# Two head pieces fetched in halves, three small VectorE jobs moved to the second row group, and a final store split in two

## The edit

Pieces 3 and 4 of the first group are fetched as two transfers of 512 KB each, one for each of the piece's two tiles, with a semaphore of their own, and split and multiplied half by half. The x of piece 4 is fetched after piece 3 and not before it, and the scalar t and the weight after piece 5 and not after piece 3. The forms of piece 3, and their two parts, are made in the second group, from the x rows that are loaded again for its residual, and the weight's low part in the second group too. The last two row tiles are stored by two transfers and not by one.

```diff
--- before.py
+++ after.py
@@ -28,17 +28,22 @@
 SIDE = {A11: 0, A12: 0, A21: 1, A22: 1}
 TILE = {A11: 0, A21: 0, A12: 1, A22: 1}
 BY_TILE = (A11, A21, A12, A22)
+OF_TILE = (slice(A11, A21 + 1, 2), slice(A22, A12 + 1, 2))
 
 
 SA, SB, SC = range(3)
 F4, F5, F6, F7 = range(4)
-FORMED = (3, 5, 7, 9, 11, 13)
-SEVEN = ((9, 11, 13), FORMED, FORMED, (3, 5, 7, 9, 11))
+SEVEN = ((9, 11, 13), (3, 5, 7, 9, 11, 13), (3, 5, 7, 9, 11, 13), (3, 5, 7, 9, 11))
+
+
+FORMED = (5, 7, 9, 11, 13, 3)
+LATE = FORMED[-1]
 
 RAW = 3
 SLOTS = 4
 STAGE = 4
 HEAD = 3
+HALVED = (3, 4)
 Z_AT = 1
 SUM_AT = 3
 STATS_AT = 4
@@ -69,6 +74,8 @@
                 sums[q, k] = n_sums
             elif q == 0 and k < HEAD:
                 n_slot, n_hi, n_lo = n_slot + 1, n_hi + BLOCKS, n_lo + BLOCKS
+            elif q == 0 and k in HALVED:
+                n_slot, n_hi, n_lo = n_slot + 1, n_hi + 2, n_lo + 2
             elif q == PAIRS - 1 and k > LAST:
                 n_slot, n_hi, n_lo = n_slot + 1, n_hi + 1, n_lo + 2
             else:
@@ -87,7 +94,7 @@
 
 def landing(n):
 
-    return n // RAW + (0 if n % RAW < HEAD else 1)
+    return len([m for m in range(n % RAW, n + 1, RAW) if m >= HEAD and m not in HALVED])
 
 
 SEVENS = [(q, k) for q in range(PAIRS) for k in SEVEN[q]]
@@ -145,6 +152,7 @@
 
         adj_landed = [sem(f"adj_landed{s}") for s in range(RAW)]
         head_landed = [[sem(f"head_landed{k}_{b}") for b in range(BLOCKS)] for k in range(HEAD)]
+        half_landed = {k: [sem(f"half_landed{k}_{i}") for i in range(PIECE)] for k in HALVED}
         x_landed = [sem(f"x_landed{s}") for s in range(STAGE)]
         first_x_landed = sem("first_x_landed")
         xt_landed = sem("xt_landed")
@@ -198,7 +206,7 @@
         last_rough_made = sem("last_rough_made")
         last_std_made = sem("last_std_made")
         last_rstd_made = sem("last_rstd_made")
-        last_stored = [sem(f"last_stored{n}") for n in range(2)]
+        last_stored = [sem(f"last_stored{n}") for n in range(3)]
 
         out_v = out.rearrange("(p i) f -> p (i f)", i=TILES)
         x_v = x.rearrange("p (i f) -> p i f", i=TILES)
@@ -233,7 +241,7 @@
                 n = q * PIECES + k
                 if q == 0 and 0 < k < HEAD:
                     load_x(k)
-                if q == 0 and HEAD - 1 <= k < PIECES - 1:
+                if q == 0 and HEAD - 1 <= k < PIECES - 1 and k != HEAD:
                     load_x(k + 1)
                 if q == 0 and k < HEAD:
                     for b in BY_TILE:
@@ -241,12 +249,19 @@
                     return
                 if n >= RAW:
                     sp.wait_ge(lo_made, LO[divmod(n - RAW, PIECES)])
+                if q == 0 and k in HALVED:
+                    for i, blocks in enumerate(OF_TILE):
+                        sp.dma_start(adj_raw[:, n % RAW, blocks, :],
+                                     adjt[0, k, :, blocks, :]).then_inc(half_landed[k][i], 16)
+                    if k == HEAD:
+                        load_x(HEAD + 1)
+                    return
                 sp.dma_start(adj_raw[:, n % RAW, :, :], adjt[q, k, :, :, :]).then_inc(adj_landed[n % RAW], 16)
 
             for q in range(PAIRS):
                 for k in range(PIECES):
                     load(q, k)
-                    if q == 0 and k == HEAD:
+                    if q == 0 and k == HEAD + 2:
                         sp.dma_start(t_col[:, :], t.rearrange("(a b) -> a b", a=1)
                                      .broadcast_to((P, 1))).then_inc(t_landed, 16)
                         sp.dma_start(w_raw[:, :].rearrange("p (h f) -> p h f", h=HALVES),
@@ -281,6 +296,15 @@
                             nc.scalar.activation(x_hi[:, 1, :], rows_x[:, 1, :], ACT.Copy).then_inc(x_hi_made, 1)
                     return
 
+                if q == 0 and k in HALVED:
+                    if s >= SLOTS:
+                        act.wait_ge(used, s - SLOTS + 1)
+                    for i, blocks in enumerate(OF_TILE):
+                        act.wait_ge(half_landed[k][i], 16)
+                        nc.scalar.activation(adj_hi[:, s % SLOTS, blocks, :], adj_raw[:, n % RAW, blocks, :],
+                                             ACT.Copy).then_inc(hi_made, 1)
+                    return
+
                 act.wait_ge(adj_landed[n % RAW], landing(n) * 16)
                 if s >= SLOTS:
                     act.wait_ge(used, s - SLOTS + 1)
@@ -356,8 +380,10 @@
                         high(q, LAST + 1)
                     if q == 0 and HEAD - 1 <= k < PIECES - 1:
                         x_high(k + 1)
-                        if k + 1 in FORMED:
+                        if k + 1 in FORMED and k + 1 != LATE:
                             f_high(k + 1)
+                    if q == 1 and k + 1 == LATE:
+                        f_high(LATE)
                     if k == SEVEN[q][-1] + DRAIN:
                         keep_p1(q)
                     if k == SCALE_AT:
@@ -398,11 +424,12 @@
             act.wait_ge(last_moments_made, 2)
             nc.scalar.activation(last_half_std[:, :], last_moments[:, :, 1], ACT.Sqrt, bias=quarter_eps[:, 0:1],
                                  scale=0.25).then_inc(last_half_std_made, 1)
-            act.wait_ge(last_norm_made, 4)
-            act.dma_start(out_v[:, (row + 6) * C:(row + 8) * C],
-                          rows_x[:, 6:8, :].rearrange("p r f -> p (r f)")).then_inc(last_stored[1], 16)
+            for i in range(2):
+                act.wait_ge(last_norm_made, 3 + i)
+                act.dma_start(out_v[:, (row + 6 + i) * C:(row + 7 + i) * C],
+                              rows_x[:, 6 + i, :]).then_inc(last_stored[1 + i], 16)
             act.wait_ge(stored, (PAIRS - 1) * 16)
-            for n in range(2):
+            for n in range(3):
                 act.wait_ge(last_stored[n], 16)
 
         @block.vector
@@ -446,6 +473,13 @@
                     return
 
                 s = s % SLOTS
+                if q == 0 and k in HALVED:
+                    for i, blocks in enumerate(OF_TILE):
+                        dve.wait_ge(hi_made, HI[q, k] - 1 + i)
+                        nc.vector.tensor_tensor(adj_lo[:, s, blocks, :], adj_raw[:, n % RAW, blocks, :],
+                                                adj_hi[:, s, blocks, :].bitcast(F32), ALU.subtract).then_inc(lo_made, 1)
+                    return
+
                 seven = k in SEVEN[q]
                 dve.wait_ge(hi_made, HI[q, k] - (1 if seven else 0))
                 nc.vector.tensor_tensor(adj_lo[:, s, :, :], adj_raw[:, n % RAW, :, :], adj_hi[:, s, :, :].bitcast(F32),
@@ -458,7 +492,10 @@
 
             def x_forms(k):
                 f, stage = FORMED.index(k), (k % STAGE) * PIECE
-                dve.wait_ge(x_landed[k % STAGE], (k // STAGE + 1) * 16)
+                if k == LATE:
+                    dve.wait_ge(rows_landed, ROW_TILES // 2 * 16)
+                else:
+                    dve.wait_ge(x_landed[k % STAGE], (k // STAGE + 1) * 16)
                 b11, b12 = rows_x[:, stage, 0:P], rows_x[:, stage, P:C]
                 b21, b22 = rows_x[:, stage + 1, 0:P], rows_x[:, stage + 1, P:C]
                 if f > 0:
@@ -590,8 +627,10 @@
                 for k in range(PIECES):
                     if q == 0 and k < HEAD:
                         x_low(k)
-                    if q == 0 and k + 1 in FORMED:
+                    if q == 0 and k + 1 in FORMED and k + 1 != LATE:
                         x_forms(k + 1)
+                    if q == 1 and k + 1 == LATE:
+                        x_forms(LATE)
                     if k + 1 in SEVEN[q]:
                         form_sums(q, k + 1)
                     if q < PAIRS - 1 or k <= LAST:
@@ -605,8 +644,10 @@
                         low_part(LAST + 2, R2_BLOCKS)
                     if q == 0 and HEAD - 1 <= k < PIECES - 1:
                         x_low(k + 1)
-                        if k + 1 in FORMED:
+                        if k + 1 in FORMED and k + 1 != LATE:
                             f_low(k + 1)
+                    if q == 1 and k + 1 == LATE:
+                        f_low(LATE)
                     if k == SEVEN[q][-1] + DRAIN:
                         drain(q)
                     if q == 0:
@@ -614,11 +655,11 @@
                             dve.wait_ge(t_landed, 16)
                             nc.vector.tensor_scalar(one_minus_t[:, :], t_col[:, :], -1.0, 1.0, ALU.mult,
                                                     ALU.add).then_inc(t_made, 1)
-                        if k == W_AT:
-                            dve.wait_ge(w_hi_made, 1)
-                            nc.vector.tensor_tensor(w_lo[:, :], w_raw[:, :], w_hi[:, :].bitcast(F32),
-                                                    ALU.subtract).then_inc(w_lo_made, 1)
                         continue
+                    if q == 1 and k == 0:
+                        dve.wait_ge(w_hi_made, 1)
+                        nc.vector.tensor_tensor(w_lo[:, :], w_raw[:, :], w_hi[:, :].bitcast(F32),
```

(9 more changed lines are left out.)

## The program it belongs to

```python
# x (4096, 256), adj (4096, 4096), weight (256, 256), t (1,), all float32
support = x @ weight
gnn = (1.0 - t) * support + t * (adj @ support)
y = x + gnn
out = (y - mean(y)) / sqrt(var(y) + 1e-5)      # over the 256 features of each row
```

## The kernel as it stood

| | |
|---|---|
| median of 3 runs | 373.98 us (373.71 to 374.07) |
| profiled execution, its span | 374.08 us, 372.3 us |
| TensorE (PE) busy | 364.2 us, 98% |
| VectorE (DVE) busy | 319.3 us, 86% |
| ScalarE (ACT) busy | 202.6 us, 54% |
| granted TensorE clock | 0.995 |
| high part of a whole piece; of 1024 columns | 1.92 us; 1.06 us |
| low part of a whole piece | 2.29 us |
| forms of piece 3: four subtractions and additions on VectorE | start 13.86, end 15.00 us |
| low part of 512 columns (forms, x) on VectorE | 0.69 us |
| DMA bandwidth from 10 to 23 us | about 400 GB/s |
| output stores of 1024 KB and 768 KB, issue to landing | 4.1 us and 3.3 us |

### Profiler output for the unedited kernel

One profiled execution on the slowest core, in us unless ns is written; L12 is line 12 of the kernel. 1 busy time (PEld: TensorE's weight loads), 2 busy tenths in 40 slices (PEclk: granted clock), 3 DMA queues, 4 the chain that ended last, 5 costly groups with the idle time before them and its releaser, 6 DMA issues.

```text
span 372.3 us, 4269 instructions
## 1 busy us (share of the span) xinstructions
PE 364.2 (98%) x1710; PEld 303.5 (82%) x1710; DVE 319.3 (86%) x358; ACT 202.6 (54%) x187; POOL 0.2 (0%) x4
## 2 busy tenths in 40 slices
PE   8999999999999999999999999999999999999993
PEld 4878888788898888888888888888889888888892
DVE  4878799999989988868999998885998998869586
ACT  5776568732635786554343598553363458654012
POOL 0000000000000000000000000000000000000000
PEclk9999999999999999999999999999999999999998
DMA  7999856568463685677633678659346458684002
GB/s 219 400 408 363 358 204 222 183 224 320 176 242 154 220 322 199 225 282 278 225 114 146 236 247 304 211 213 347 125 206 225 169 194 323 224 285 162 2 0 113
DMA packets 18723, 84.42 MB, mean 227 GB/s; under 512 B 2192, under 2 KB 2704, under 8 KB 10512
## 3 DMA queue, kind: packets, MB, share of 16 engines
q1 hardware_dynamic: 17696, 79.70, 58.7%
q10 hardware_dynamic: 1008, 4.46, 3.2%
HBM read 79.95 MB, written 4.19 MB: 226 GB/s over the span
## 4 chain that ended last, share of the span: by engine, by line
PE 92%; DMA 3%; SPq 2%; DVE 1%; ACT 1%; issue 0%; DVEq 0%; ACTq 0%
PE banks L705 86%; PE banks L775 5%; DMA adj_raw<-adj_cols 3%; SPq L240 2%; PE banks L829 1%; DVE adj_lo L451 1%; SPq L226 1%; ACT adj_hi L289 1%; PE banks L810 0%; DVE rows_x L672 0%; DVE stats L546 0%; DVE rows_x L645 0%; DVE last_std L686 0%; DVEq L99 0%; ACT last_half_std L399 0%
## 5 line engine op out<-in xcount | busy, mean ns | idle before, releaser
L705 PE MATMUL banks<-adj_hi,x_hi 128*128 128x512 f32 (+1 forms) x400 | 153.3, 383 | 0.9 <-DVE adj_lo L451 0.9
L705 PE MATMUL banks<-adj_lo,x_hi 128*128 128x512 f32 (+1 forms) x400 | 153.1, 383 | 0.0
L705 PE MATMUL banks<-adj_hi,x_lo 128*128 128x512 f32 (+1 forms) x400 | 153.1, 383 | 0.0
L451 DVE TENSOR_TENSOR adj_lo<-adj_raw,adj_hi 128x2048 fp32r<-128x2048 f32 x59 | 134.4, 2286 | 20.9 <-ACT adj_hi L289 15.2
L289 ACT ACTIVATE adj_hi<-adj_raw 128x2048 fp32r<-128x2048 f32 x41 | 78.3, 1915 | 47.2 <-PE banks L705 23.1
L705 PEld LDWEIGHTS banks<-adj_hi,x_hi 128*128 128x128 f32 x400 | 75.2, 188 | 16.0 <-issue 1.6
L705 PEld LDWEIGHTS banks<-adj_hi,x_lo 128*128 128x128 f32 x400 | 75.2, 188 | 14.8
L705 PEld LDWEIGHTS banks<-adj_lo,x_hi 128*128 128x128 f32 x400 | 75.2, 188 | 14.6
L291 ACT ACTIVATE adj_hi<-adj_raw 128x1024 fp32r<-128x1024 f32 x20 | 21.2, 1060 | 33.0 <-PE banks L705 31.7
L297 ACT ACTIVATE adj_hi<-adj_sum 128x1536 fp32r<-128x1536 f32 x20 | 29.8, 1489 | 15.7 <-PE banks L705 15.7
L456 DVE TENSOR_TENSOR adj_lo<-adj_sum,adj_hi 128x1536 fp32r<-128x1536 f32 x20 | 35.0, 1752 | 1.7 <-ACT adj_hi L297 1.7
(11 more groups left out here) (86 smaller groups left out, 292.5 us busy)
## 6 DMA issues: line engine op xcount, KB each, us to landing
adj_raw<-adj_cols SPq DMA_DIRECT2D x61, 1024.0 KB, 4.9
rows_x<-x_rows SPq DMA_DIRECT2D x31, 256.0 KB, 6.1
z<-x_cols SPq DMA_DIRECT2D x16, 256.0 KB, 5.1
adj_raw<-adj_cols SPq DMA_DIRECT2D x12, 256.0 KB, 7.0
out<-rows_x ACTq DMA_DIRECT2D x3, 1024.0 KB, 4.1
out<-rows_x ACTq DMA_DIRECT2D x1, 768.0 KB, 3.3
rows_x<-x_rows ACTq DMA_DIRECT2D x2, 128.0 KB, 4.6
w_raw<-weight SPq DMA_DIRECT2D x1, 256.0 KB, 9.9
```

The lines of the kernel that those rows point to most:

```text
L451: nc.vector.tensor_tensor(adj_lo[:, s, :, :], adj_raw[:, n % RAW, :, :], adj_hi[:, s, :, :].bitcast(F32), ALU.subtract).then_inc(lo_made, 1)
L705: mm = nc.tensor.matmul(ps, wp, ap[:, s, b, cols], start=(first and i == 0), stop=(last and i == 2))
```

## Forecast, written ahead of the run

The prediction took TensorE, busy 98% of the span, to bound the kernel. It summed 373.98 - 1.06 (gap in the head) - 0.25 (tail), with 0 for the moved work, to 372.7 us, range 372.1 to 373.5.

## On the chip

About level: a run takes 0.39% less time than it did.

The changed kernel takes 372.78 us (median of 6 runs, 372.34 to 373.11) where the kernel before takes 374.07 (373.71 to 374.69). The ratio is 0.9961, 95% interval 0.9948 to 0.9975: 1.3 us less. The profiled execution's span fell from 372.3 to 371.0 us.

What follows compares the result with a forecast made beforehand.

Steps and rivals of the forecast that it cites:

- The gap in the head: Ahead of piece 3, TensorE's 1.06 us wait closes, as the halves are ready near 20 and 21.5, before 22.58 us.
- The closed gap is the gain: From the head to the end: closing TensorE's one gap there brings its whole -1.06 us.
- The moved work is worth nothing: Second pair: VectorE gets about 2.5 us more from forms and low parts, no wait arises, 0 us.
- The margin in the second group: At piece 2 there, VectorE's 5 to 7 us of margin shrink to 3 or 4, without a wait.
- The last stores: Tail: row tile 6 leaves 0.3 us sooner, last store halved, one more 0.34 us issue mostly hidden: about -0.25 us.

## Afterwards

### Why the prediction was right, and which of its steps were not

The forecast was 372.7 us (372.1 to 373.5), by a closed gap in the head (-1.06 us) and split last stores (-0.25). Measured were 372.78 us against 374.07, ratio 0.9961 (0.9948 to 0.9975), -1.3 us. The forecast total is nearly the measured one, but a good part of it came about in another way.

**Main cause.** Two engines have to be there before piece 12 of the first group can be multiplied: TensorE, done with piece 11, and VectorE, done with the low part of piece 12. In the kernel before they arrive level, at 71.37 us (TensorE) and 71.32 (VectorE). The change moves both. Fetching and splitting pieces 3 and 4 in halves, with the loads reordered, closes TensorE's gap ahead of piece 3 (start at 22.31 us in place of 23.64), and piece 9 lands 0.5 us sooner with it. From piece 9 to piece 12 VectorE never pauses; taking the weight's low part out of its first group shortens that stretch from 28.53 to 27.92 us. So piece 12 starts at 70.33 and not at 71.47, 1.14 us sooner, and everything behind it keeps that; the split last store adds 0.15. With the halves alone the kernel took 373.69 us against 374.29 (ratio 0.9984, 0.9971 to 0.9997): the gap closed in the same way, but TensorE was then free at 69.91 us and could begin piece 12 only at 71.05. With the weight's low part alone put back it took 373.60 us (0.9983, 0.9967 to 1.0). With the halves undone and all else as changed it took 373.66 us, and a wait of 1.14 us ahead of piece 3 was back. These intervals overlap that of the whole change, so it is the traces that show the mechanism: in all eight kernels run, piece 12 starts when the later of the two engines is there, and VectorE's stretch is 28.5 us with the weight's low part in it and 27.9 without.

**The gap in the head.** Said: the two halves of piece 3 are ready near 20 and 21.5 us, ahead of the 22.58 at which TensorE could take it. Measured: both ready at 20.97, no wait. Right. The price of the halves was small: VectorE took 2.49 us for piece 4 in two instructions and 2.29 for a whole piece. The Trainium skill, "VectorE: DVE Perf Modes", section on the TRN2 errata, gives a float32 tensor_tensor of N elements (N + 151)/0.96 ns, by which a second instruction costs an estimated 0.16 us; the trace agrees, with 2.49 - 2.29 = 0.20 us.

**The closed gap is the gain.** This step failed, and that its number came out near is luck. The forecast took the whole 1.06 us through to the end since TensorE waited nowhere else. That a wait is absent says nothing on how near one is. TensorE in fact came to piece 12 1.46 us sooner (69.91 for 71.37; 0.27 of it came from a head that happened to run faster in that execution) and then waited 0.42 us there, where it had waited 0.10. The 1.14 us that stayed are VectorE's, in this pair of executions 0.61 from the moved weight work and 0.53 from piece 9, and the forecast had neither.

**The moved work is worth nothing.** The forecast put down 0 us for the forms of piece 3 and the weight's low part together. That is wrong for the second. The weight's low part is 0.6 us of VectorE's stretch, and once the halves are in, VectorE is the later engine at piece 12. With it moved alone TensorE was the later engine at piece 12 (71.07 for VectorE's 70.57) and the time fell by 0.37 us, with an interval (0.9974 to 0.9999) that does not exclude 0.1. For the forms of piece 3 no worth shows: with them alone back in the first group the kernel took 373.09 us, a ratio of 0.9958 (0.9944 to 0.9972).

**The margin in the second group.** Said: VectorE is 5 to 7 us ahead of TensorE at piece 2 of the second group, and 3 or 4 of them stay once the moved work is there. No wait arose, as forecast. But the margin was read at the nearest piece, and the nearest is not the tightest: with the weight's low part made five times and not once, 2.91 us more of VectorE work there, TensorE waited 0.35 us until 129 and 0.61 until 140 us. The kernel took 374.25 us against the 373.09 of the one with the forms put back, timed beside it, 1.16 us more, and its span was 1.6 us above the changed kernel's (372.6 against 371.0). So only some 1.3 to 1.8 us of margin were left.

**The last stores.** Said -0.25 us: the first row tile leaves sooner and the last transfer is half as large, against one more issue of 0.34 us, mostly hidden. From the end of the last normalization to the end of the span it is 2.56 or 2.57 us in the three kernels with the joint store and 2.39 to 2.47 in the five with single stores: about -0.15. The mechanism is right, and the hidden issue is the term that was mis-sized. The second issue starts only after the first (the two take 0.82 us from 368.29), so it ends 0.52 us behind the last normalization, where the single one ended 0.38 behind it. The Trainium skill, "DMA: Bandwidth & Descriptors", section on the anatomy of one DMA, puts, for transfers issued by GpSimd, most of a fixed 2.0 us down to the receipt of the last bytes, beside bytes over 436 GB/s; by that, halving 256 KB saves an estimated 0.3 us and no more. These stores are issued by ScalarE, and the trace agrees in kind: the shortest output store went from 2.0 to 1.7 us between issue and landing.

**Why piece 9 lands sooner.** Not forecast. The low parts of piece 3 end at 20.97 us and not at 23.50, so its raw buffer is free sooner and SyncE issues the fetch of piece 6 at 20.99 and not at 23.52. In the kernel before DMA then moved fewer bytes for some 4 us. Windows of 2 us of the kernel before (busy us of each engine, granted clock, DMA share, GB/s):

```profile
28.00:30.00 2.00, 2.00 (x11) 1.65 (x10) 2.00 (x3) 0.96 (x3) 0.00 (x0) 1.00 1.12 273
30.00:32.00 2.00, 2.00 (x11) 1.65 (x10) 1.97 (x5) 2.00 (x2) 0.00 (x0) 1.00 0.84 310
```

and of the changed one:

```profile
28.00:30.00 2.00, 2.00 (x10) 1.67 (x9) 1.29 (x1) 1.19 (x2) 0.00 (x0) 1.00 1.02 398
30.00:32.00 2.00, 2.00 (x10) 1.67 (x9) 2.00 (x4) 1.27 (x1) 0.00 (x0) 1.00 1.07 437
```

The fetch of piece 9 itself goes out no sooner, at 34.77 us in the kernel before and at 35.00 in the changed one:

```profile
34.77 0.33 SPq L244 DMA_DIRECT2D adj_raw<-adj_cols  x1
...
35.00 0.33 SPq L259 DMA_DIRECT2D adj_raw<-adj_cols  x1
```

What shrinks is the time from there to VectorE's first instruction on piece 9, from 42.79 - 34.77 = 8.02 us to 42.26 - 35.00 = 7.26. It is 7.16 to 7.28 us in the five profiled executions with halves and 8.02 to 8.23 in the three with whole pieces. VectorE begins piece 9 at 41.58 to 42.38 us in the five and at 42.65 to 43.14 in the three. The likely reason is that less is still ahead of it in the queue, as the fetches of pieces 6 and 7 went out 2.5 us sooner and the slack stretch from 28 to 32 us is gone. That was read from the traces and not tried by itself, and why DMA moved only 273 GB/s at a share of 1.12 there stays open. The new order of loads was always changed together with the halves, so how much of either effect, the closed gap or the sooner landing, is its doing stays open.

### What to carry to other kernels

When the bound engine has a single wait, ask before counting it as gain how near the second engine is at every later place: find the stretch in which that engine never pauses, and compare when it is ready with when the bound engine is free. Here they were 0.05 us apart, and closing the one gap alone brought 0.60 us where the whole change brought 1.3. A margin has to be read over the whole unbroken stretch behind the moved work, since arrears surface where the buffers run out, here 50 us later.

### What the runs showed that was not expected

- Work of 0.6 us taken off an engine that is not the bound one shortened its stretch by exactly that in every profiled execution (27.92 to 27.94 against 28.52 to 28.54 us), while the landing of piece 9 varied from 41.58 to 43.14: the stretch is a sharper measure of such an edit than the time, whose interval is about 0.5 us to either side.
- The head's 72 matmuls, the same in all, took 16.48 us from the first to piece 3 in the changed kernel (5.83 to 22.31) and 17.1 with the forms back (5.67 to 22.77), without a gap ahead of piece 3 and at a granted clock of 1.00 in the windows from 5 us on; in the slower head the first pair started 0.99 us before the second, in the faster one 0.53. What makes this difference was not settled.
- DMA moved about 400 GB/s in both kernels from 10 to 28 us, and splitting two transfers in a full queue, with the loads behind them reordered, still paid: work on piece 3 started sooner, and so its buffer was free 2.5 us sooner.
